# The last chunk's end in halves of 256 tokens, with filler products on TensorE

**Trace summary.** One profiled execution on the slowest core, in us unless ns is written; L12 is line 12 of the kernel. 1 busy time (PEld: TensorE's weight loads), 2 busy tenths in 40 slices (PEclk: granted clock), 3 DMA queues, 4 the chain that ended last, 5 costly groups with the idle time before them and its releaser, 6 DMA issues. The chain is left out here.

```text
span 1291.3 us, 43625 instructions
## 1 busy us (share of the span) xinstructions
PE 1171.7 (91%) x17942; PEld 579.3 (45%) x17942; DVE 681.2 (53%) x1622; ACT 1038.0 (80%) x1482; POOL 174.3 (13%) x211
## 2 busy tenths in 40 slices
PE   8888898898898999999999999978989999998995
PEld 5322232232222356677999998742223223222222
DVE  5224757757646576554666666643335433333335
ACT  4599999999999854443666666549999999999992
POOL 5111211111010020333000010223220000000000
PEclk9999999999999999999999999989999999999997
DMA  7236735535637243211443454222120000010001
GB/s 200 63 122 200 257 100 161 180 100 160 204 99 223 88 125 101 95 61 50 118 134 112 117 152 131 73 81 80 41 61 10 24 23 2 20 27 3 2 3 65
DMA packets 106305, 124.94 MB, mean 97 GB/s; under 512 B 25091, under 2 KB 89310, under 8 KB 106142
## 3 DMA queue, kind: packets, MB, share of 16 engines
q1 hardware_dynamic: 89088, 85.95, 21.7%
q0 software_dynamic: 9328, 29.37, 7.2%
q10 hardware_dynamic: 7726, 7.26, 1.9%
HBM read 70.27 MB, written 46.95 MB: 91 GB/s over the span
## 5 line engine op out<-in xcount | busy, mean ns | idle before, releaser
L888 ACT ACTIVATE prob<-banks 128x1024 f32<-128x1024 f32 (+1 forms) x832 | 771.8, 1052 | 8.1 <-PE banks L1679 4.5
L1694 PE MATMUL banks<-prob,v 64*32 64x512 f32 x6656 | 442.6, 593 | 0.6 <-ACT prob L888 0.6
L1679 PE MATMUL banks<-zone,kst 52*32 52x512 f16 x6528 | 337.6, 385 | 85.5 <-ACT prob L888 79.8
L1679 PEld LDWEIGHTS banks<-zone,kst 52*32 52x32 f16 x6528 | 92.7, 89 | 493.8 <-ACT prob L888 479.0
L1694 PEld LDWEIGHTS banks<-prob,v 64*32 64x32 f32 x6656 | 118.7, 106 | 21.6 <-ACT prob L888 2.4
L2327 PE MATMUL banks<-xsT_d,w 128*128 128x128 f16 x1776 | 123.6, 219 | 2.1 <-issue 1.2
L2327 PEld LDWEIGHTS banks<-xsT_d,w 128*128 128x128 f16 x1776 | 108.6, 98 | 10.9 <-issue 7.7
L2338 PE MATMUL banks<-w,hh 128*128 128x256 f16 x592 | 107.0, 273 | 0.0
L2124 DVE TENSOR_TENSOR hl<-hid,hh 128x128 f16<-128x128 f32 x296 | 83.2, 291 | 30.4 <-ACT hh L2051 22.3
L2047 ACT ACTIVATE hid<-banks,b 128x128 f32<-128x128 f32 x222 | 74.5, 369 | 25.0 <-PE banks L2327 20.6
L2290 PE MATMUL banks<-w,hh 128*128 128x256 f16 x480 | 80.6, 276 | 2.0 <-DVE outb_d L2209 2.0
(11 more groups left out here) (275 smaller groups left out, 1285.2 us busy)
## 6 DMA issues: line engine op xcount, KB each, us to landing
weight_parts<-late SPq DMA_DIRECT2D x54, 256.0 KB, 3.8
w<-weight_parts POOLq DMA_DIRECT2D x24, 512.0 KB, 3.9
late<-in_L_ffn_W_r SPq DMA_DIRECT2D x43, 256.0 KB, 4.2
weight_parts<-more SPq DMA_DIRECT2D x26, 256.0 KB, 3.1
zone<-q_parts SPq DMA_DIRECT2D x180, 32.0 KB
slot_rows<-late POOLq DMA_DIRECT2D x14, 384.0 KB, 4.2
more<-in_L_ffn_W_r SPq DMA_DIRECT2D x21, 256.0 KB, 3.9
xs_d<-slot_rows ACTq DMA_DIRECT2D x39, 128.0 KB, 2.1
```

Source lines behind the costliest of these rows:

```text
L888: nc.scalar.activation(prob[0:m, t % P_RING, 2 * (n % 2):2 * (n % 2) + 2, :], score[G % S_RING][0:m, :, :], ACT.Exp, scale=0.25).then_inc( ...
L1679: last = nc.tensor.matmul(score[G % S_RING][j:j + wide, a, :], kst[stack, 2 * q + n % 2, t * P + j:t * P + j + wide], qst[stack, u % Q_RIN ...
L1694: last = nc.tensor.matmul(outp[u % 2][GROUP * j:GROUP * (j + 1), a, :], v[rows, t, u % NQ, j, :], prob[rows, (u * KT + t) % P_RING, j, :], ...
```

**Old kernel.**

| | us |
|---|---|
| median of three runs | 1292.52 |
| the profiled execution | 1293.05 |
| its span | 1291.3 |
| PE busy in the span | 1171.7 (91%) |
| ACT busy | 1038.0 (80%) |
| DVE busy | 681.2 (53%) |
| POOL busy | 174.3 (13%) |
| mean granted TensorE clock | 0.987 |

**Task.**

```python
x = x + _L0_xattn_ref(_layernorm(x), ctx_1024, ctx_1024, ...)
x = x + _L0_ffn_ref(_layernorm(x), ...)          # 2 shared, 8 routed experts, top 2
x = x + _L1_xattn_ref(_layernorm(x), ctx_1024, ctx_1024, ...)   # ... return out @ Wo + bo
x = x + _L1_ffn_ref(_layernorm(x), theta, phi, theta_noise, phi_noise)

def _layernorm(x, axis=-1, eps=1e-05):
    m = jnp.mean(x, axis=axis, keepdims=True)
    v = jnp.var(x, axis=axis, keepdims=True)
    return (x - m) / jnp.sqrt(v + eps)

def _L1_ffn_ref(x, theta, phi, theta_noise, phi_noise):
    real = jnp.einsum('bti,io->bto', x, jnp.cos(theta + theta_noise))
    imag = jnp.einsum('bti,io->bto', x, jnp.sin(phi + phi_noise))
    return jnp.sqrt(real * real + imag * imag)
```

**Modification.** The end of the last chunk of the second attention goes by 256 tokens: moments, root, normalising, transposes and split are done for tiles 0 and 1, then for tiles 2 and 3. The power on Pool becomes a root on ScalarE and a reciprocal on DVE, for two tiles at a time. A turned bank now holds both halves of the features of 256 tokens. Each tile's wave products have a bank of their own (banks 4 to 7). The adds of the three earlier chunks go from DVE to Pool. In the pauses of TensorE the product `keep_running` is repeated, 12 times ahead of the projection, 4 and 8 times behind its halves, and 4 times behind the first transposes; it reads the wave weights and writes bank 4, which the first tile's products overwrite later. Layer 0 is untouched.

```diff
--- before.py
+++ after.py
@@ -290,6 +290,8 @@
             added, power_ready, rooted, final_done, out_stored = (
                 sem(n) for n in ("added", "power_ready", "rooted", "final_done", "out_stored"))
             tail_step, tail_high, squared = (sem(n) for n in ("tail_step", "tail_high", "squared"))
+            early_final, tail_root, tail_scale, tail_normed, tail_turned, tail_low, tail_waved = (
+                sem(n) for n in ("early_final", "tail_root", "tail_scale", "tail_normed", "tail_turned", "tail_low", "tail_waved"))
 
         m_added, m_stat, m_var, m_rstd, m_xn, m_turned, m_copied, m_query, m_split, m_qstored = (
             sem(f"m_{n}") for n in ("added", "stat", "var", "rstd", "xn", "turned", "copied", "query", "split", "qstored"))
@@ -331,6 +333,14 @@
         def side_bank(name, c, i):
             u = unit_of(name, c, i)
             return outp[(u + 1) % 2][:, at[name, c, i] % 2, :] if u < UNITS else tailbank[at[name, c, i] % len(tailbank)]
+
+        def turn_bank(h):
+
+            return tailbank[(at["out", NC - 1, 0] + DH + h) % len(tailbank)]
+
+        def wave_bank(i):
+
+            return banks[:, 2 * S_RING + i, :]
 
         def packed(c, i):
 
@@ -617,12 +627,12 @@
                 sp.wait_ge(g.w0_loaded, 16)
             else:
                 for c in range(NC - 1):
-                    sp.wait_ge(final_done, c + 1)
+                    sp.wait_ge(early_final, c + 1)
                     sp.dma_start(g.out[c * CH:(c + 1) * CH, :].rearrange("(t p) d -> p t d", p=P),
                                  g.x[:, c * TPC:(c + 1) * TPC, :]).then_inc(out_stored, 16)
                 for i in range(TPC):
                     t = (NC - 1) * TPC + i
-                    sp.wait_ge(final_done, NC + i)
+                    sp.wait_ge(final_done, i + 1)
                     sp.dma_start(g.out[t * P:(t + 1) * P, :], g.x[:, t, :]).then_inc(out_stored, 16)
                 sp.wait_ge(out_stored, 16 * (NC - 1 + TPC))
 
@@ -768,8 +778,8 @@
                     scales(c - 1)
                     if first:
                         split_rows(c - 1)
-            scales(NC - 1)
             if first:
+                scales(NC - 1)
                 split_rows(NC - 1)
                 pool.wait_ge(g.slots_filled, 16 * (FILLS + 1))
             else:
@@ -777,6 +787,10 @@
                     pool.wait_ge(tile_gathered[i], 16 * 2)
                 for c in range(1, NC):
                     pool.wait_ge(gathered[c], 16 * GATHERS)
+                for c in range(NC - 1):
+                    tiles = slice(c * TPC, (c + 1) * TPC)
+                    pool.wait_ge(rooted, c + 1)
+                    nc.gpsimd.tensor_tensor(g.x[:, tiles, :], g.x[:, tiles, :], power[:, tiles, :], ALU.add).then_inc(early_final, 1)
 
 
         @block.scalar
@@ -905,14 +919,17 @@
                 c = NC - 1
                 for n in range(c):
                     root(n * TPC, (n + 1) * TPC)
-                for h in range(DH):
-                    act.wait_ge(side_done, at["xturn", c, h] + 1)
-                    nc.scalar.activation(xpT[:, 0, h, :], side_bank("xturn", c, h), ACT.Copy).then_inc(tail_high, 1)
+                for h in range(2):
+                    act.wait_ge(ovar_ready, c + h + 1)
+                    nc.scalar.activation(orstd[:, 2 * h:2 * h + 2], ovar[:, 2 * h:2 * h + 2], ACT.Sqrt).then_inc(tail_root, 1)
+                    act.wait_ge(tail_turned, h + 1)
+                    nc.scalar.activation(xpT[:, 0, :, h * D:(h + 1) * D], turn_bank(h).rearrange("p (d s) -> p d s", d=DH),
+                                         ACT.Copy).then_inc(tail_high, 1)
                 for i in range(TPC):
-                    act.wait_ge(side_done, at["wave", c, i] + 1)
+                    act.wait_ge(tail_waved, i + 1)
                     if i >= 2:
                         act.wait_ge(power_ready, c * TPC + i - 1)
-                    nc.scalar.activation(square[i % 2], side_bank("wave", c, i), ACT.Square).then_inc(squared, 1)
+                    nc.scalar.activation(square[i % 2], wave_bank(i), ACT.Square).then_inc(squared, 1)
                     if i:
                         root(c * TPC + i - 1, c * TPC + i)
                 root(NT - 1, NT)
@@ -1294,11 +1311,6 @@
                 dve.wait_ge(side_free, at["wave", c, i] + 1)
                 nc.vector.tensor_tensor(power[:, n, :], spread[:, 0:D], spread[:, D:2 * D], ALU.add).then_inc(power_ready, 1)
                 dve.wait_ge(power_ready, n + 1)
-
-            def final(c):
-                tiles = slice(c * TPC, (c + 1) * TPC)
-                dve.wait_ge(rooted, c + 1)
-                nc.vector.tensor_tensor(g.x[:, tiles, :], g.x[:, tiles, :], power[:, tiles, :], ALU.add).then_inc(final_done, 1)
 
             def claim_late():
 
@@ -1441,23 +1453,40 @@
                 dve.wait_ge(rooted, NC + i)
                 nc.vector.tensor_tensor(g.x[:, n, :], g.x[:, n, :], power[:, n, :], ALU.add).then_inc(final_done, 1)
 
+            def last_moments(h):
+                base = 2 * TPC * (NC - 1) + 4 * h
+                for n in range(2):
+                    dve.wait_ge(ostat_step, base + n + 1)
+                    nc.vector.bn_aggr(omv[:, 2 * h + n, :], ostats[:, 2 * h + n, :]).then_inc(ostat_step, 1)
+                dve.wait_ge(ostat_step, base + 4)
+                nc.vector.tensor_scalar_add(ovar[:, 2 * h:2 * h + 2], omv[:, 2 * h:2 * h + 2, 1], LN_EPS).then_inc(ovar_ready, 1)
+
+            def last_normalise(h):
+                dve.wait_ge(tail_root, h + 1)
+                nc.vector.reciprocal(oscale[:, 2 * h:2 * h + 2], orstd[:, 2 * h:2 * h + 2]).then_inc(tail_scale, 1)
+                dve.wait_ge(tail_scale, h + 1)
+                for i in (2 * h, 2 * h + 1):
+                    nc.vector.tensor_scalar(on[:, i, :], g.x[:, (NC - 1) * TPC + i, :], omv[:, i, 0:1], oscale[:, i:i + 1],
+                                            ALU.subtract, ALU.mult).then_inc(tail_normed, 1)
+
             def take_last_turned(h):
+                tokens = slice(h * D, (h + 1) * D)
                 dve.wait_ge(tail_high, h + 1)
-                nc.vector.tensor_tensor(xpT[:, 1, h, :], side_bank("xturn", NC - 1, h), xpT[:, 0, h, :], ALU.subtract).then_inc(side_free, 1)
+                nc.vector.tensor_tensor(xpT[:, 1, :, tokens], turn_bank(h).rearrange("p (d s) -> p d s", d=DH),
+                                        xpT[:, 0, :, tokens], ALU.subtract).then_inc(tail_low, 1)
 
 
             c = NC - 1
             if not first:
                 finish_halves()
                 add_projection(c, 0)
-                final(0)
+                last_moments(0)
+                last_normalise(0)
                 add_projection(c, 1)
-                out_moments(c)
-                final(1)
-                out_normalise(c)
-                for h in range(DH):
-                    take_last_turned(h)
-                final(2)
+                take_last_turned(0)
+                last_moments(1)
+                last_normalise(1)
+                take_last_turned(1)
                 last_waves()
                 return
             finish(UNITS - 1)
@@ -1844,8 +1873,46 @@
                                          g.w[0][:, DH + h // 4, part, (h % 4) * D:(h % 4 + 1) * D],
                                          start=(h == 0 and k == 0), stop=(h == HT - 1 and k == 2))
 
+            def last_turns(h):
+                pe.wait_ge(tail_normed, 2 * (h + 1))
+                for d in range(DH):
+                    for i in range(2):
+                        last = nc.tensor.transpose(turn_bank(h)[:, (2 * d + i) * P:(2 * d + i + 1) * P],
+                                                   on[:, 2 * h + i, d * P:(d + 1) * P], g.ident[:])
+                last.then_inc(tail_turned, 1)
+
+            def last_wave(i):
+                for h in range(DH):
+                    for k, (a, b) in enumerate(PRODUCTS):
+                        last = nc.tensor.matmul(wave_bank(i), xpT[:, b, h, i * P:(i + 1) * P], g.wave[:, a, h, :],
+                                                start=(h == 0 and k == 0), stop=(h == DH - 1 and k == len(PRODUCTS) - 1))
+                last.then_inc(tail_waved, 1)
+
+            def keep_running(count):
+
+                for n in range(count):
+                    nc.tensor.matmul(wave_bank(0), g.wave[:, 0, 0, 0:P], g.wave[:, 0, 0, :], start=True, stop=True)
+
             c = NC - 1
             hidden_ahead(0, 6)
+            if not first:
+                pe.wait_ge(side_free, sides_before(UNITS))
+                keep_running(12)
+                for i in range(DH):
+                    for n in range(2):
+                        for k in range(DH):
+                            project_out(c, i, n, k)
+                    keep_running((4, 8)[i])
+                last_turns(0)
+                keep_running(4)
+                pe.wait_ge(tail_low, 1)
+                last_wave(0)
+                last_turns(1)
+                last_wave(1)
```

(17 more changed lines are left out.)

**After the run.** New time over old: 0.9974, so close to no change.

The changed kernel takes 1289.15 us (median of 14 runs, 1286.22 to 1292.88), the kernel before 1291.98 us (14 runs). The ratio is 0.9974, with a 95% interval of 0.9962 to 0.9985: about 3.4 us less, with an interval of 1.9 to 4.9 us. The medians alone are 2.8 us apart. The forecast was 1285.5 us, 7.0 less than the median known then, in a range of 1283.5 to 1288.5; the measured median lies 0.65 us above that range. The direction was right and the size was not.

A forecast was written before the change was run, and what follows sets the result against it. The last 30 us were taken as a single chain through DVE, TensorE and ScalarE, its largest piece the 24 wave products. -5.6 and -1.8 us sum to -7.4, fillers take back some 0.4, giving 1285.5 us, between 1283.5 and 1288.5.

The forecast's parts named there:

- off the path: Early adds, last stretch: leave DVE (1.21 us each) for Pool (about 2.4 us each), with no cost in the sum.
- slower case: Kernel end: fillers fail to hold the clock and delay products, Pool's adds slow DVE; about 1293.5 us, chance 0.02.
- the fillers fill the pauses: TensorE pauses before projection and wave products: filler products fill them, so the clock stays near 1.00.
- Behind the last operand: Wave products: only 12 left after the last operand, at 0.21 us each, 2.6 us instead of 8.23: -5.6 us.
- The last operand: Chain ahead of the last wave products: operand ready at about 1277 instead of 1278.8: -1.8 us.
- Its alternative: Wave products: clock stays at half, the 12 products cost 2.6 us more, time about 1288.5; no separate chance given.
- that loss: Before the first transposes: eight fillers (1.7 us) run ahead; fillers holding back a real product take some 0.4 us back.

**Why the prediction was right in its direction and too large in its size.**

**The main cause of the shortfall: the three early adds that went to Pool are not off the path.** The forecast was 1285.5 us (1283.5 to 1288.5), measured were 1289.15. The change moved three adds of 1024 elements from DVE to Pool (GpSimd). The prediction called them off the path and priced only Pool's time (2.4 us each, measured 2.44); in its sum they cost nothing. They ran beside DVE's division of the first 256 tokens by the softmax sums. Two fused DVE operations with both tensors in SBUF went from 0.48 us each to 1.74 and 2.44, and the projection started 3.2 us late. With nothing else changed but these adds put back on DVE, the end of the kernel, from the first copy of the last chunk to the last add, took 20.71 us instead of 24.70. The kernel's ratio to the one before was then 0.9951 (0.9935 to 0.9967) instead of 0.9974 (0.9962 to 0.9985), with intervals that just overlap. The kernel before with these adds moved to Pool, and no other change, shows the same two operations at 1.65 and 2.44 us, and the changed kernel without fillers at 1.73 and 2.44. The prediction had named this cost, 3.5 us for half of Pool's 7, but only inside a slower case with a chance of 0.02.

The Trainium skill's page SBUF — State Buffer, in its section "SBUF: two separate sides", has this rule: DVE and GpSimd share a pair of ports that one of them holds for a whole instruction while the other stands still, and a DVE operation with two SBUF inputs is one that needs it against a GpSimd operation that reads SBUF. The traces agree: with Pool's adds cut from 1024 to 256 elements, the waits shrank and the two operations took 0.81 and 0.83 us; and in the changed kernel the copy from PSUM (0.41), the add with one operand in PSUM (0.42) and DVE's transposes (0.45), all beside a running Pool add, were not longer.

**The clock in the projection.** The prediction said that the fillers fill the pauses and keep the clock near 1.00. The pause ahead of the projection had been 3.4 us and twelve fillers fill 2.76 of it; stretched by Pool's adds it was 6.7 us, and 3.96 of it stayed idle. The first 3.5 us of the projection ran at 0.53, which cost 0.79 us more than in the kernel with the adds on DVE, where it ran at 1.00. The 3.22 us of the two DVE operations and these 0.79 account, to 0.02 us, for the 3.99 us between the two kernels.

**Behind the last operand: -5.6 us forecast, -5.54 measured.** The last operand is the low part of the second 256 tokens, which the last wave products wait for. The forecast put only 12 of the 24 wave products behind it, at full clock. From the last operand to the last add it was 10.37 us before and 4.83 after. Twelve products are left there and take 2.76 us (forecast 2.6). This term held in its size; its reason, that the fillers keep the clock up, did not (see below).

**The last operand: -1.8 us forecast, +1.55 measured.** This is the term that failed, since it held nothing for Pool's adds. With the adds back on DVE it is -2.43 (15.89 us behind the first copy, where it was 18.32), so the forecast for the halves, the ScalarE root and the DVE reciprocal was somewhat too small, and Pool's adds turned it over. Of the -2.43, about 0.4 us come from the projection at full clock, which the sum had not priced: without fillers, and with the adds on DVE, it is -2.06. No run parts the halves from the root and the reciprocal; in the traces the time from the variances to the first normalising operation went from 2.02 us to 0.47.

**What the fillers are worth.** The sum tied the waves' full clock to them. Its alternative had the twelve products at half the clock, 2.6 us more, and a time of about 1288.5; 1285.5 and 2.6 make 1288.1, and the rest isn't accounted for. Tying the clock to the fillers was wrong: without a filler the changed kernel has a granted clock of 1.00 over the transposes and wave products. The halves leave TensorE pauses of 1.5 us at most there, where the whole chunk left one of 6.25 us, and on the kernel before filling most of that one, and the shorter pauses beside it, was enough: with fillers alone its 24 wave products went from 8.23 to 5.34 us and its end to 24.67 us. So the fillers and the halves are two ways to the same clock. Behind the halves the fillers won 0.38 us where the adds were on DVE and lost 1.06 where they were on Pool, by holding back the first transposes by 1.10 us; these two differences are read from single traces, and the times of the kernels do not show them. The forecast had named that loss and put it at 0.4.

**What stays open.** In the traces the changed kernel's end is 3.99 us shorter, by the ratio the kernel is 3.4 us shorter (1.9 to 4.9). For fillers alone 4.02 stand against 2.3 (0.9 to 3.9). One trace was read for each kernel, and the part ahead scatters by some microseconds, so whether the end itself varies from run to run isn't known. The mean granted clock of 20 runs of the kernel before goes from 0.985 to 0.992, so the time at half the clock does vary; where in the kernel it does is not recorded.

**What to carry to other kernels.**

Work moved to an idle Pool was not free here, because DVE operations on the path that read two tensors from SBUF ran beside it. Look at which DVE operations fall into its time; place it elsewhere, give it back to DVE in DVE's own pauses (here, three adds of 1.21 us held back DVE's split of the first half by 0.5 us), or cut it short: twelve adds of 256 elements left the end of this kernel 3.06 us shorter than three of 1024 did. Before filling TensorE's pauses with extra products, see how long they still are once the chain itself is cut finer, and end the fillers before the next real product can start.

**What the runs showed of the hardware that was not expected.**

- A DVE operation with two SBUF operands waits even for a Pool add that began just before it. The second fused operation started at 1264.30, when the second Pool add was already under way (it started close to 1264.0), and took 2.44 us, the length of that whole add. The adds stand back to back on Pool, and still DVE gets through between them: both fused operations ended about 0.3 us behind the end of a Pool add, while the next one was running. One that started 0.2 us before the recorded end of the last Pool add took its usual 0.48.
- With Pool's adds in short pieces even DVE's small add on the variances (128x2) took 0.34 us instead of 0.17 while Pool worked; the cause wasn't looked for.
- The clock falls after work has come back, not only in the pause: in the changed kernel with the adds on DVE and no fillers, behind a pause of 3.43 us, the first pair of projection products took 0.67 us, later pairs 1.06. In the runs without fillers, pauses of 1.4 to 2.5 us were followed by wave products at full speed.
